# GpSimd instead of VectorE normalises the first graph's attention residual

## The chip, the cores and the metric

The kernel runs on the 8 cores of one Trainium2 chip. The batch of 16 graphs is cut into 8 pairs, so each core computes two graphs, called graph 0 and graph 1 here, and no core waits for another. The metric is the device time in microseconds (us) of the slowest core. A profiled execution also gives, for each core, the span from its first to its last instruction and the clock that TensorE was granted.

Each core has five engines with instruction streams of their own: TensorE (PE in the profile, its weight loads PEld), VectorE (DVE), ScalarE (ACT), GpSimd (POOL) and SyncE (SP), which issues the DMAs here. Within a stream, instructions start in order. Between streams only semaphores order them.

## The reference

Each graph has 512 nodes with 384 features and a weighted adjacency matrix. Cut to what matters:

```python
def _layernorm(x, axis=-1, eps=1e-05):
    m = jnp.mean(x, axis=axis, keepdims=True)
    v = jnp.var(x, axis=axis, keepdims=True)
    return (x - m) / jnp.sqrt(v + eps)

# first layer: attention with 12 heads of 32, masked by the adjacency
q, k, v = (split_heads(x @ W + b) for W, b in ((Wq, bq), (Wk, bk), (Wv, bv)))
scores = q @ k.T / sqrt(32) + beta * adj
probs = softmax(where(adj > 0, scores, -9e15))
x = _layernorm(x + merge_heads(probs @ v))          # the root is taken here

# second layer, twice over: h = x
u = (left = h @ (h @ W_left.T).T for j >= i, right = h @ (h @ W_right.T).T for j < i) / sqrt(384)
e = exp(u) * adj
h = relu(layer_norm(e / e.sum() @ (h @ W_lin.T + b_lin)) * a + b)
x = _layernorm(x + h)
```

The line marked "the root is taken here" is what the change touches, for graph 0: `(x - m) / sqrt(v + eps)` over 512 nodes of 384 features.

## The kernel before, in words

The 512 nodes of a graph lie in four tiles of 128 partitions. Attention is worked off in 6 groups, three per graph, of 4 heads each. A group has 16 steps (4 heads by 4 tiles of queries), so the attention loop has 96 steps, numbered T = 0 to 95; `at(4, 5)` is T = 4 x 16 + 5 = 69. In each step TensorE computes one 128x512 block of scores (L481); VectorE adds the mask and keeps the row's least value (`mask`, L1058); ScalarE takes the exponential (L821); four steps later TensorE transposes that block (L488), and VectorE or ScalarE, in turn, copies the transposed block out of PSUM (`copy_pT`, L1067 on VectorE, L829 on ScalarE). Half a group of probabilities is multiplied by the values in one run of 32 short matmuls (L504).

The second layer of graph 0 begins inside this loop, since graph 0's attention is done after group 2. The order is written out by hand in tables of step numbers:

- After the third group of graph 0, GpSimd adds the attention to the input (`y[0]`, the add now at L1569) and raises `y_ready`.
- VectorE gathers mean and variance of the four tiles in steps 63 to 67 (`moments0`, `mean_var0`, L1093 and L1098) and raises `mv_done`.
- GpSimd, which waits for that in `inverse_std0`, adds epsilon (L1462) and takes the power -1/2 (L1464), and raises `rstd_done`.
- VectorE, in step `DVE_NORM0` = 69, waits for `rstd_done` and writes the four tiles (y - mean) x rstd in place (`layernorm0`, L1104), and raises `x1_ready`. In the loop this stands behind the mask of step 69 and ahead of the mask of step 70.
- TensorE, in steps 71, 73 and 75 (`PE_FEATURES0`), transposes `y[0]` for the second layer, one block of 128 features a step (`features`, L616). The first of the three waits for `x1_ready`; each later one waits until VectorE has read the one before out of the PSUM bank (`feature_lo`, L1128), which itself follows ScalarE's rounded copy (`feature_hi`, L846).
- From step 77 on TensorE computes the projections of the second layer (`side`, L640) beside the last attention steps.

Behind `inverse_std0(0)` GpSimd has `layer_weight_lo(2)` (L1469), whose operand ScalarE writes in step 82, then the corrections of the adjacency's diagonal blocks. Graph 1's residual is normalised later, by VectorE, by the same `layernorm0`.

Of the kernel before, what the change touches and what calls it, by code (L numbers as in the profile page):

```python
# [30 lines left out]
NT = N // P  # L31
# [47 lines left out]
def build(nc, ctx, x, xT, adj, adjT, Wq, bq, Wk, bk, Wv, bv, beta, WT_left, WT_right, WT_lin, b_lin, ln_a, ln_b,  # L79
# [13 lines left out]
    def over(*generations):  # L93
# [24 lines left out]
    stats, mv = sb("stats", [P, NT, 6]), sb("mv", [P, NT, 2])  # L118
    var_e, rstd = sb("var_e", [P, NT]), sb("rstd", [P, NT])
# [8 lines left out]
    y = [sb(f"y{u}", [P, NT, D]) for u in range(NB)]  # L128
# [90 lines left out]
    y_ready, bn_done, mv_done, var_done, rstd_done, x1_ready = (  # L219
        sem("y_ready"), sem("bn_done"), sem("mv_done"), sem("var_done"), sem("rstd_done"), sem("x1_ready"))  # L220
# [795 lines left out]
    def _(dve):  # L1016
# [84 lines left out]
        def layernorm0(u):  # L1101
            dve.wait_ge(rstd_done, u + 1)
            for n in range(NT):
                last = nc.vector.tensor_scalar(y[u][:, n, :], y[u][:, n, :], mv[:, n, 0:1], rstd[:, n:n + 1],  # L1104
                                               ALU.subtract, ALU.mult)
            last.then_inc(x1_ready, 1)
# [199 lines left out]
        for T in range(TILES):  # L1306
            G, t = divmod(T, SUBS)
            mask(T)
            if T == 0:
                picked(*PICKED_BY_DVE[-1])  # L1310
            if T == W_V[1]:
                first_lo(w_v, wv_stage, slice(0, D), 1.0, wv_hi, wv_lo)
            if T in DVE_V0:
                if T == DVE_V0[0]:
                    dve.wait_ge(bv_loaded, 16)
                attention_value(0, DVE_V0.index(T))
            if T % 2 == 0 and T >= HG:
                copy_pT(T - HG)
            if T in DVE_V:
                attention_value(1, DVE_V.index(T))  # L1320
            for group, tile in LO_Q.items():
                if T == tile:
                    part_lo(group, ps_w[0], q_hi, bq_col, q_part, q_stacked, q_lo)
            for group, tile in LO_K.items():
                if T == tile:
                    part_lo(group, ps_w[1], k_hi, bk_col, k_part, k_stacked, k_lo)
            if t == DVE_INVERT and G:
                invert(G - 1)
            if T in PE_O:
                normalise(G - 1)  # L1330
            if T in DVE_MOMENTS0:
                moments0(0, DVE_MOMENTS0.index(T))
            if T == DVE_MOMENTS0[-1] + 1:
                mean_var0(0)
            if T == DVE_NORM0:
                layernorm0(0)
            if T in PE_FEATURES0:
                feature_lo(0, PE_FEATURES0.index(T))
            if T - 3 in PE_SIDES0:
                side_lo(0, DC + PE_SIDES0.index(T - 3))  # L1340
# [97 lines left out]
    def _(pool):  # L1438
# [21 lines left out]
        def inverse_std0(u):  # L1460
            pool.wait_ge(mv_done, u + 1)
            nc.gpsimd.tensor_scalar(var_e[:, :], mv[:, :, 1], EPS, None, ALU.add).then_inc(var_done, 1)  # L1462
            pool.wait_ge(var_done, u + 1)
            nc.gpsimd.tensor_tensor(rstd[:, :], var_e[:, :], half_neg[:, :], ALU.pow).then_inc(rstd_done, 1)  # L1464

        def layer_weight_lo(n):
            w = weights[n % 3]
            pool.wait_ge(wl_hi, n + 1)
            nc.gpsimd.tensor_tensor(w[:, 1, :, :], stages[n % 2], w[:, 0, :, :].bitcast(F32),  # L1469
                                    ALU.subtract).then_inc(wl_lo, 1)  # L1470
# [98 lines left out]
        nc.gpsimd.tensor_tensor(y[0][:, :, :], att[:, :, :], y[0][:, :, :], ALU.add).then_inc(y_ready, 1)  # L1569
        layer_weight_lo(1)  # L1570
        inverse_std0(0)
        layer_weight_lo(2)
        pool.wait_ge(masks_ready, 3)
        diagonals(0)
# [61 lines left out]
```

## Time and profile before

| | us |
|---|---|
| median of 3 runs | 330.26 |
| lowest and highest of them | 329.5, 330.97 |
| the profiled execution | 332.48 |
| its slowest core's span (core 2) | 330.8 |
| its other cores' spans | 326.2 to 328.5 |

The engines of the slowest core, from the page of the profile (busy us, share of the span, instructions):

```
PE 304.1 (92%) x1956; PEld 255.4 (77%) x1956; DVE 243.1 (73%) x582; ACT 191.0 (58%) x407; POOL 114.5 (35%) x122
```

The time of an execution is that of its slowest core, some 1.7 us above the span (332.48 against 330.8). The granted clock of TensorE is given as a share of 2.4 GHz: 1.00 is that level, 0.50 is 1.2 GHz, and values between are means over a stretch that holds both. The cores run the same program, but they differ in when the clock falls, and so in their spans.

### The profile page before, as it was taken

The numbers are of one execution on the slowest core, as the hardware profiler recorded it, in microseconds if no ns is written. First come the engines' busy times: TensorE is split into PE (matmuls) and PEld (weight loads), VectorE is DVE, ScalarE is ACT, GpSimd is POOL, SyncE is SP. The second block draws the span as 40 slices with busy tenths as digits, with TensorE's granted clock in tenths as the row PEclk, the third lists the DMA queues.
The fourth block names the chain that finished last, engine by engine and source line by source line (L and its number), as shares of the span: only waits on it lengthen the run. The fifth ranks groups of instructions, "written<-read, shape, count | busy, mean of one in ns | idle before, by whom it ended". The sixth has DMA issues, their size and how long they took to land.

```text
span 330.8 us, 5700 instructions; the slowest of 8 cores (326.2 to 330.8 us)
## 1 busy us (share of the span) xinstructions
PE 304.1 (92%) x1956; PEld 255.4 (77%) x1956; DVE 243.1 (73%) x582; ACT 191.0 (58%) x407; POOL 114.5 (35%) x122
## 2 busy tenths in 40 slices
PE   1979999999999979899999999999999999899980
PEld 0768977877787646687779968998799998798970
DVE  2796677988978796876756993568855587689885
ACT  4475888888978976688741554037420274114564
POOL 6099249940000920035040901930033000455054
PEclk9997999999999969999999999999999999999995
DMA  6825744794422249000029200100000000000013
GB/s 142 236 90 133 199 123 104 199 265 99 103 66 67 54 89 317 17 3 1 3 37 248 90 2 0 69 4 1 0 2 0 2 0 1 0 2 1 2 48 143
DMA packets 17772, 24.49 MB, mean 74 GB/s; under 512 B 3280, under 2 KB 10960, under 8 KB 17744
## 3 DMA queue, kind: packets, MB, share of 16 engines
q1 hardware_dynamic: 17744, 24.13, 26.8%
q8 instruction: 16, 0.26, 0.3%
q14 instruction: 12, 0.10, 0.1%
HBM read 14.95 MB, written 1.57 MB: 50 GB/s over the span
## 4 chain that ended last, share of the span: by engine, by line
PE 66%; DVE 14%; issue 5%; POOL 4%; ACT 4%; DMA 4%; SPq 1%; POOLq 0%; DVEq 0%; ACTq 0%
PE bank L640 13%; PE bank L488 12%; PE bank L665 7%; PE bank L709 7%; PE bank L504 7%; PE bank L456 5%; PE bank L481 5%; PE bank L691 4%; PE bank L463 3%; DMA bias<-in_adj 3%; DVE sm L1058 1%; DVE z L1237 1%; DVE pT L1067 1%; DVE stats L1093 1%; POOL weights L1559 1%
## 5 line engine op out<-in xcount | busy, mean ns | idle before, releaser
L821 ACT ACTIVATE sm<-sm,least 128x512 f32<-128x512 f32 x96 | 69.4, 723 | 15.5 <-DVE least L1058 14.6
L1058 DVE CUSTOM_DVE_ANT_0 sm<-bank,bias 128x512 f32<-128x512 f32 x96 | 65.3, 684 | 14.0 <-PE bank L481 13.2
L488 PE MATMUL bank<-ident,sm 128*128 128x128 f32 x384 | 59.9, 280 | 4.1 <-DVE pT L1067 3.8
L488 PEld LDWEIGHTS bank<-ident,sm 128*128 128x128 f32 x384 | 46.8, 143 | 20.1 <-issue 7.7
L1067 DVE COPY pT<-bank 128x512 f32<-128x512 f32 x48 | 32.9, 686 | 13.9 <-PE bank L488 13.9
L456 PE MATMUL bank<-xs,weights 128*128 128x512 f32 x108 | 34.4, 438 | 8.7 <-ACT xs L794 6.7
L481 PE MATMUL bank<-k_stack,q_stack 96*128 96x512 f32 x96 | 42.1, 439 | 0.0
L829 ACT COPY pT<-bank 128x512 f32<-128x512 f32 x48 | 27.7, 577 | 16.3 <-PE bank L488 15.9
L1491 POOL TENSOR_TENSOR m_ends<-m_left 128x384 f32<-128x384 f32 x4 | 4.1, 1024 | 81.7 <-DVE m_right L1134 81.7
L640 PE MATMUL bank<-xs,weights 128*128 128x512 f32 x108 | 29.8, 408 | 1.1 <-DVE m_left L1134 0.6
L456 PEld LDWEIGHTS bank<-xs,weights 128*128 128x128 f32 x108 | 20.7, 206 | 12.8 <-issue 5.3
L1469 POOL TENSOR_TENSOR weights<-x_raw,weights 128x1152 fp32r<-128x1152 f32 x3 | 8.0, 2677 | 60.6 <-ACT weights L839 60.6
L709 PE MATMUL bank<-vals,e_part 128*128 128x386 f32 x144 | 26.2, 340 | 1.3 <-DVE z L1219 1.3
L709 PEld LDWEIGHTS bank<-vals,e_part 128*128 128x128 f32 x144 | 25.5, 189 | 1.9 <-DVE z L1219 1.6
L640 PE MATMUL bank<-hT,weights 128*128 128x512 f32 x108 | 25.8, 395 | 0.8 <-DVE m_left L1134 0.6
L504 PE MATMUL bank<-pT,v 128*32 128x256 f32 x384 | 24.8, 401 | 0.0
L640 PEld LDWEIGHTS bank<-hT,weights 128*128 128x128 f32 x108 | 19.9, 188 | 6.0 <-DVE m_left L1134 1.0
L640 PEld LDWEIGHTS bank<-xs,weights 128*128 128x128 f32 x108 | 18.7, 189 | 4.7 <-DVE m_left L1134 1.0
L862 ACT CAST vals<-bank 128x384 fp32r<-128x384 f32 x12 | 5.7, 479 | 26.8 <-PE bank L665 13.5
L866 ACT ACTIVATE e_row<-e_row 128x512 f32<-128x512 f32 x16 | 10.1, 632 | 19.0 <-DVE e_row L1163 18.8
L504 PEld LDWEIGHTS bank<-pT,v 128*32 128x32 f32 x384 | 11.7, 114 | 10.9 <-issue 4.2
L481 PEld LDWEIGHTS bank<-k_stack,q_stack 96*128 96x128 f32 x96 | 18.5, 193 | 2.0
(172 smaller groups left out, 602.5 us busy)
## 6 DMA issues: line engine op xcount, KB each, us to landing
q_stack<-q_hi_part SPq DMA_DIRECT2D x40, 64.0 KB, 2.0
k_stack<-k_hi_part SPq DMA_DIRECT2D x40, 64.0 KB, 2.0
aT<-in_adjT SPq DMA_DIRECT2D x2, 1024.0 KB, 7.9
x_raw<-in_xT SPq DMA_DIRECT2D x6, 256.0 KB, 3.8
y<-in_x SPq DMA_DIRECT2D x2, 768.0 KB, 8.2
q_stack<-q_lo_part SPq DMA_DIRECT2D x20, 64.0 KB, 2.0
bias<-in_adj SPq DMA_DIRECT2D x1, 1024.0 KB, 5.4
k_stack<-k_lo_part SPq DMA_DIRECT2D x16, 64.0 KB, 2.0
```

The costliest lines, as they stand in the source:

```text
L456: last = nc.tensor.matmul(to[:, :], w[:, s, h, c * P:(c + 1) * P], xs[:, t, h, :], start=(part == order[0] and h == 0), stop=(part == orde ...
L481: nc.tensor.matmul(ps_s[T % 3][:, :], q_stack[G % 3][:, j, n * P:(n + 1) * P], k_stack[G % 3][:, j, :], start=True, stop=True).then_inc(s_ ...
L488: last = nc.tensor.transpose(ps_t[T % 2][:, m * P:(m + 1) * P], sm[:, T % RING, m * P:(m + 1) * P], ident[:, :])
L504: last = nc.tensor.matmul(ps_o[j * HD:(j + 1) * HD, 2 * h * P:(2 * h + 2) * P].rearrange("p (a q) -> p a q", a=2), v_sb[group_graph(G)][:, ...
L640: last = nc.tensor.matmul(ps_p[bank(k, r)][:, :], w[:, s, h, c * P:(c + 1) * P], hT[k % 2][:, t, h, :], start=(part == 0 and h == 0), stop ...
L665: last = nc.tensor.matmul(value_bank(k, n)[:, 0:D], hT[k % 2][:, s, h, n * P:(n + 1) * P], w[:, t, h, :], start=(n_mm == 1), stop=(n_mm == ...
L691: last = nc.tensor.matmul(to[:, lo:hi], m[:, s, h, t * P:(t + 1) * P], hT[k % 2][:, q, h, lo:hi], start=(n_mm == 1), stop=(n_mm == 9))
L709: last = nc.tensor.matmul(to[:, 0:HW], e_rows[:, s, t, n * P:(n + 1) * P], values[:, q, t, :], start=(n_mm == 1), stop=(n_mm == 3 * NT))
L821: nc.scalar.activation(tile, tile, ACT.Exp, bias=least[:, T % RING:T % RING + 1], scale=-1.0, accum_out=sums[G % 2][:, n, j:j + 1]).then_i ...
L829: nc.scalar.copy(pT[:, phase_buffer(T), j, :, :], ps_t[1][:, :].rearrange("p (m q) -> p m q", m=NT)).then_inc(pt_odd, 1)
L1058: nc.vector.tensor_tensor_reduce(out=sm[:, T % RING, :], in0=ps_s[T % 3][:, :], in1=bias[u][:, t // HG, :], scale=1.0, scalar=BIG, op0=ALU ...
L1067: nc.vector.tensor_copy(pT[:, phase_buffer(T), j, :, :], ps_t[0][:, :].rearrange("p (m q) -> p m q", m=NT)).then_inc(pt_even, 1)
```

## The change

VectorE's call of `layernorm0(0)` in step 69 is removed. GpSimd, directly behind `inverse_std0(0)`, waits for its own `rstd_done` and issues four instructions with the same operands and the same two operations, one per tile; the last raises `x1_ready`. Nothing else is changed: `layernorm0(1)` stays on VectorE.

```diff
             if T == DVE_MOMENTS0[-1] + 1:
                 mean_var0(0)
-            if T == DVE_NORM0:
-                layernorm0(0)
             if T in PE_FEATURES0:
                 feature_lo(0, PE_FEATURES0.index(T))
...
         layer_weight_lo(1)
         inverse_std0(0)
+        pool.wait_ge(rstd_done, 1)
+        for n in range(NT):
+            last = nc.gpsimd.tensor_scalar(y[0][:, n, :], y[0][:, n, :], mv[:, n, 0:1], rstd[:, n:n + 1], ALU.subtract, ALU.mult)
+        last.then_inc(x1_ready, 1)
         layer_weight_lo(2)
         pool.wait_ge(masks_ready, 3)
         diagonals(0)
```

VectorE's stream around step 69 before. The rows named ISA are the masks (L1058 writes `sm`, then `least`), and L1104 is the normalisation:

```order
L1067 COPY pT<-bank 128x512 [waits pv_done,t_done]
L1058 ISA sm,least<-bank,bias 128x512 [waits t_done,s_done]
L1058 ISA least 128x1
L1104 TENSOR_SCALAR y<-y,mv,rstd 128x384 [waits rstd_done]
L1104 TENSOR_SCALAR y<-y,mv,rstd 128x384 x3
L1058 ISA sm,least<-bank,bias 128x512 [waits t_done,s_done]
L1058 ISA least 128x1
L1067 COPY pT<-bank 128x512 [waits pv_done,t_done]
```

In the changed kernel the two rows of L1104 are gone, and the mask of step 70 follows that of step 69 directly. GpSimd's stream at the same place, before:

```order
L1569 TENSOR_TENSOR y<-att,y 128x1536 [waits xn_loaded,normed]
L1469 TENSOR_TENSOR weights<-stage,weights 128x1152 [waits wl_hi]
L1462 TENSOR_SCALAR var_e<-mv 128x4 [waits mv_done]
L1464 TENSOR_TENSOR rstd<-var_e,half_neg 128x4 [waits var_done]
L1469 TENSOR_TENSOR weights<-x_raw,weights 128x1152 [waits wl_hi]
```

And in the changed kernel, where the line numbers are two less up to the new line 1572:

```order
L1567 TENSOR_TENSOR y<-att,y 128x1536 [waits xn_loaded,normed]
L1467 TENSOR_TENSOR weights<-stage,weights 128x1152 [waits wl_hi]
L1460 TENSOR_SCALAR var_e<-mv 128x4 [waits mv_done]
L1462 TENSOR_TENSOR rstd<-var_e,half_neg 128x4 [waits var_done]
L1572 TENSOR_SCALAR y<-y,mv,rstd 128x384 [waits rstd_done]
L1572 TENSOR_SCALAR y<-y,mv,rstd 128x384 x3
L1467 TENSOR_TENSOR weights<-x_raw,weights 128x1152 [waits wl_hi]
```

The four instructions stand between the root and the next weight split; TensorE's, ScalarE's and SyncE's streams are the same in both kernels.

## Rows read from the trace of the kernel before

**Rows 1.** Spans and mean granted clock of five of the eight cores.
```profile
core 0: 326.7 us, clock 0.990
...
core 2: 330.8 us, clock 0.974
core 3: 326.8 us, clock 0.987
core 4: 328.5 us, clock 0.979
...
core 6: 327.1 us, clock 0.987
```

**Rows 2.** Page, the chain that ended last: shares of the span by engine.
```profile
PE 66%; DVE 14%; issue 5%; POOL 4%; ACT 4%; DMA 4%; SPq 1%; POOLq 0%; DVEq 0%; ACTq 0%
```

**Rows 3.** Timeline of core 2: start us, us, instruction [idle before it <-releaser].
```profile
121.33 1.05 POOL L1464 TENSOR_TENSOR rstd<-var_e,half_neg 128x4 f32<-128x4 f32 x1
...
122.34 3.48 PE L504 MATMUL bank<-pT,v 128*32 128x256 f32 x32
...
122.64 1.65 DVE L1104 TENSOR_SCALAR y<-y,mv,rstd 128x384 f32<-128x384 f32 x4
...
126.92 0.60 PE L616 MATMUL bank<-ident,y 128*128 128x128 f32 x4
...
128.98 0.66 PE L616 MATMUL bank<-ident,y 128*128 128x128 f32 x4
```

**Rows 4.** Timeline of core 0, the same stretch.
```profile
118.80 1.05 POOL L1464 TENSOR_TENSOR rstd<-var_e,half_neg 128x4 f32<-128x4 f32 x1
120.10 1.65 DVE L1104 TENSOR_SCALAR y<-y,mv,rstd 128x384 f32<-128x384 f32 x4
121.81 0.66 PE L616 MATMUL bank<-ident,y 128*128 128x128 f32 x4
124.94 0.66 PE L616 MATMUL bank<-ident,y 128*128 128x128 f32 x4 [0.49 <-DVE xs L1128]
```

**Rows 5.** Timeline of core 4, the same stretch.
```profile
118.95 1.05 POOL L1464 TENSOR_TENSOR rstd<-var_e,half_neg 128x4 f32<-128x4 f32 x1
119.96 3.58 PE L504 MATMUL bank<-pT,v 128*32 128x256 f32 x32
122.55 0.72 ACT L821 ACTIVATE sm<-sm,least 128x512 f32<-128x512 f32 x1 [1.35 <-DVE least L1058]
124.64 0.60 PE L616 MATMUL bank<-ident,y 128*128 128x128 f32 x4
```

**Rows 6.** Timeline of core 3, the same stretch.
```profile
118.63 1.05 POOL L1464 TENSOR_TENSOR rstd<-var_e,half_neg 128x4 f32<-128x4 f32 x1
122.93 0.60 PE L616 MATMUL bank<-ident,y 128*128 128x128 f32 x4
```

**Rows 7.** GpSimd's groups by form, core 2: busy us, mean ns | idle before.
```profile
L1453 POOL TENSOR_SCALAR bias_t<-bias 128x512 f32<-128x512 f32 x7 | 13.5, 1935 | 11.4 <-DMA bias<-in_adj 10.8 <-POOL bias L1458 0.2
L1455 POOL TENSOR_SCALAR bias<-bias,beta_neg 128x512 f32<-128x512 f32 x7 | 11.0, 1574 | 0.7
L1458 POOL TENSOR_TENSOR bias<-bias,bias_t 128x512 f32<-128x512 f32 x7 | 9.0, 1284 | 0.6
L1547 POOL TENSOR_SCALAR tri_up<-tri_low 128x128 f32<-128x128 f32 x1 | 0.3, 297 | 0.1
```

**Rows 8.** Stretches of core 4: busy us (x) by engine, PEclk, DMA share, GB/s.
```profile
112.00:116.00 4.00, 2.60 (x18) 1.91 (x16) 4.00 (x12) 2.66 (x6) 1.94 (x1) 1.00 0.42 103
116.00:120.00 4.00, 2.90 (x15) 2.18 (x17) 4.00 (x15) 3.19 (x10) 1.28 (x2) 0.56 0.34 82
120.00:124.00 4.00, 4.00 (x38) 1.88 (x38) 2.51 (x8) 2.01 (x5) 0.00 (x1) 0.58 0.76 155
124.00:128.00 4.00, 3.49 (x27) 2.75 (x25) 3.35 (x8) 2.99 (x8) 0.00 (x0) 1.00 0.99 301
```

**Rows 9.** The same stretches of core 0, and a later one of core 2.
```profile
116.00:120.00 4.00, 2.92 (x38) 2.05 (x42) 4.00 (x15) 3.19 (x10) 1.28 (x2) 1.00 0.37 86
120.00:124.00 4.00, 3.57 (x33) 2.42 (x26) 3.57 (x11) 2.65 (x7) 0.00 (x0) 1.00 0.90 217
...
137.00:180.00 43.00, 42.67 (x340) 34.14 (x330) 28.21 (x67) 26.76 (x62) 11.87 (x17) 1.00 0.20 47
```

**Rows 10.** GpSimd's own steps around the root, timeline of core 2.
```profile
121.02 0.23 POOL L1462 TENSOR_SCALAR var_e<-mv 128x4 f32<-128x4 f32 x1 [4.72 <-DVE mv L1098]
...
145.71 2.67 POOL L1469 TENSOR_TENSOR weights<-x_raw,weights 128x1152 fp32r<-128x1152 f32 x1 [23.33 <-ACT weights L839]
```

## The prediction, as it was put on record before the changed kernel ran

> **What bounds the kernel now.** I read the spans and clocks first, then the chain of waits, then the timeline around the changed place on several cores, because the cores differ there, and last GpSimd's groups by form for a price. The spans [rows 1] say that one core, core 2, ran 2.3 us behind the next slowest, core 4 (330.8 against 328.5), at the lowest clock (0.974). The execution took 332.48, 1.7 above its span; 328.5 + 1.7 = 330.2 is nearly the median of the runs, 330.26, so cores like core 4 stand for an ordinary run, and core 2 for a poor one. The chain [rows 2] is TensorE's for 66%, and behind the changed place it is almost unbroken: between 137 and 180 us TensorE is busy 42.67 of 43 us [rows 9]. There is no slack there in which a late start could be made good, so what the change does to the moment at which TensorE gets past its feature transposes (L616, steps 71 to 75) it does to the end.
>
> The moment itself: the root is ready on GpSimd at 119.85 on core 0, 120.00 on core 4, 122.38 on core 2 and 119.68 on core 3 (start plus 1.05). TensorE starts the first L616 at 121.81, 124.64, 126.92 and 122.93 [rows 3 to 6]. So from the root to the transposes there lie
>
> - core 0: 1.96 us. VectorE's four instructions end at 120.10 + 1.65 = 121.75, and L616 follows 0.06 later. Here the normalisation is the last thing awaited.
> - core 3: 3.25 us, core 4: 4.64 us, core 2: 4.54 us. VectorE is through at 124.29 on core 2, yet TensorE comes to L616 only at 126.92, since its product with the values (L504) takes 3.48 us there and 3.58 us on core 4, at the lower clock. The normalised tiles lie ready 2.6 us before anyone reads them.
>
> Core 1 has the pattern of core 0, core 6 that of core 3, and cores 5 and 7 that of core 4. The slower cores are those with the slack.
>
> **What the change removes.** VectorE loses four instructions in a row, 1.65 us [rows 3, 4]. What stood behind them was the mask of step 70, whose exponential ScalarE awaited for 1.35 us on core 4 [rows 5]. On cores 2 and 4 this was hidden: TensorE was still in L504 when that exponential ended (122.55 + 0.72 against 119.96 + 3.58 = 123.54), so removing it gains about nothing. On core 0, VectorE's backlog shows between the first and the second L616: 124.94 - 121.81 = 3.13 us, where core 2, whose VectorE had caught up, takes 128.98 - 126.92 = 2.06. The change gives core 0 up to 3.13 - 2.06 = 1.07 us back, but later than the wait that it adds.
>
> **What it adds.** Four instructions on GpSimd behind the root, each 128x384, float32, in place, subtract and multiply with two operands per partition. The trace has no such form, so I bound one of them.
>
> - From below, L1547: 128x128, multiply and add with two constants, 297 ns [rows 7]. Three times the columns is at most 3 x 297 = 0.89 us, and less if part of the 297 is fixed: were half of it, 0.15 + 3 x 0.15 = 0.59. It is the only row of some width with two arithmetic operations, but it has no operand per partition.
> - The nearest in operands is L1455, one multiplication by an operand per partition: 1574 ns for 512 columns, 1.18 for 384. The nearest in number of operations is L1453, a compare and a multiplication: 1935 ns, so 1.45 for 384. Scaling by columns takes the fixed part down too, so both are a little low.
> - From above, two passes of L1455's price: 2 x 1.18 = 2.36.
>
> I take 1.5 us, by L1453 and a little for the two operands; both L1453 and L1455 ran seven times at steady durations, while L1547 is one small instruction. Four are 6.0 us. Before them is GpSimd's wait for its own semaphore, 0.08 us (end of L1462 at 121.25, start of L1464 at 121.33 [rows 3, 10]), and behind them TensorE's, 0.06 as on core 0. From root to L616 that is 6.14 us.
>
> The Trainium skill ("GPSIMD Engine Reference", Engine selection) holds that two-input work is about twice as slow on GpSimd as on VectorE but one-input work roughly at line rate. An estimate by that page is 384 elements at 1.2 GHz, 0.32 us, and a dispatch, so under 0.6 us each. L1455 is one-input work and took 1574 ns, far from line rate, and longer than the two-input L1458 at 1284; only L1547 bears the rule out. If it held for the new instructions, the sum would be about 2.4 us, which is the first rival.
>
> **The sum by core.** Delay of L616 is 6.14 less the gap before: core 2, 6.14 - 4.54 = 1.60; core 4, 1.50; core 3, 2.89; core 0, 4.18 less the 1.07 that VectorE gives back, 3.11. New spans: core 2, 332.4; core 4, 330.0; core 3, 329.7; core 0, 329.8; core 6 like core 3, 327.1 + 2.9 = 330.0. The cores move together, and the slowest moves by 1.5 to 1.6, not by the 3 to 4 us which a look at core 0 alone would give. Against the profiled execution's 332.48 the sum is 334.1; against the median 330.26 it is 331.8.
>
> **The clock.** On core 4 TensorE was busy 2.60 of 4 us between 112 and 116 and then ran at 0.56 and 0.58 for 8 us; core 0 kept 1.00 [rows 8, 9]. That cost is in the gaps: from the root to the second L616 core 0 took 5.09 us, core 4 (its second L616 is 2.05 behind the first) 6.69, so 1.6 more. The change adds an idle stretch on TensorE right behind this: 1.5 us on core 4, and some 4 to 5 us on core 0 (from about 121.5 to 126.0). Core 0 will likely fall, which is 1.6 on top of 3.11 at worst, 326.7 + 4.7 = 331.4; core 4 may fall a second time within its steps 71 to 76, at up to 1.6. The time is the slowest core's, so a fall on any of the later ones counts. I take 0.7, a little under half of 1.6.
>
> The Trainium skill ("TensorE: Matmul & The Clock Gate", Part 1) says that throttling is the default and that activity releases it, so that idleness brings the lower level back. Core 4's fall behind its thin stretch agrees; core 0, thin as well at 2.92 of 4, did not fall, so the trace leaves the moment open. Left out, the forecast would be 331.8; with a full fall 333.4.
>
> What else is queued behind the new instructions: on GpSimd, the weight split L1469, which idled 23.33 us for ScalarE until 145.71 [rows 10]. The new work ends on core 2 at about 128.5, 17 us before. It delays nothing there. VectorE's masks read one operand from PSUM and one from SBUF beside them, as they did beside L1453 and L1455, which kept their steady times; I charge nothing.
>
> Forecast: 330.26 + 1.55 + 0.7 = 332.5.
>
> **The rivals.**
>
> 1. Not slower: GpSimd runs the pair fast. The place is the wait of L616, the price 4 x d + 0.14, and it decides at the slack of cores 2 and 4: with 4.54 us there, d up to 1.10 costs those cores nothing. With L1547's 0.59 to 0.89 the root-to-L616 time is 2.5 to 3.7 us; cores 0 and 1 move by 0.5 to 1.7 less 1.07, the slow ones not at all, 330.2. At L1455's 1.18 it is 4.86 and slow cores lose 0.3: 330.6. For it: L1547, and that steady times for L1453 may be the compare's. Against: L1455, plain multiplication, is slow as well. Chance 0.28.
> 2. A full fall of the clock on a late core, with d as forecast: 330.26 + 1.6 + 1.6 = 333.4. For it: thin stretches fell on six of eight cores just before. Against: cores 2 and 4 are at 1.00 again with work behind and ahead. Chance 0.15.
> 3. The pair costs two passes, d = 2.2 to 2.4: root to L616 9.6 us, 9.6 - 4.6 = 5.0, so 335.3. For it: operands per partition seem dear. Against: L1453 does two operations for only 0.36 us more than L1455's one. Chance 0.11.
> 4. Faster: VectorE's relief closes idle gaps, TensorE keeps its clock on cores that fell, and GpSimd is as fast as in rival 1: 1.07 back at most, 329.2. Against: the falls come at 116 to 118, ahead of the changed place. Chance 0.04.
>
> **How the numbers follow.** The forecast's case has the rest, 0.42, with its own range of 331.4 to 333.3. Within 0.5% of 330.26 (328.6 to 331.9; a measurement of this kernel can tell about that much from no change) lie rival 1 and a quarter of the forecast's case: 0.28 + 0.10 = 0.38. Slower: 0.32 + 0.15 + 0.11 = 0.58. Faster 0.04. The range that leaves 2 in 10 out, most of rival 3 above and rival 4 with the low part of rival 1 below, is 330.0 to 334.8.
>
> **What would show it.** In the profile of the changed kernel: line 1572 on GpSimd with a mean near 1.5 us for each (0.5 to 0.9 is rival 1, over 2 rival 3); the first L616 about 6.1 us behind the end of the root on every core, with an idle stretch of TensorE or its weight loads ahead of it put down to GpSimd; 2.06 us to the second L616 on cores that had 3.13; stretches between 120 and 132 us with a clock under 1.00 where there was none for the clock term; and TensorE still full from the projections on, shifted as a whole. The prediction is wrong if L616 doesn't wait for GpSimd, or if it waits and the span doesn't move by as much.

## The result, and the profile after

The changed kernel took 333.15 us (median of 4 runs, 332.64 to 333.87). The kernel before took 329.88 beside it (4 runs, 329.27 to 330.97). The ratio is 1.0088 with a 95% interval of 1.0058 to 1.0117, so it is slower by 0.9%, about 3 us. The forecast was 332.5, 2.2 us slower, with a range of 330.0 to 334.8. In a few executions of some kernels the cores of one die show a lower clock and the time is some per cent longer; medians below count them, while ratios, intervals and means over runs leave them out.

The page of the changed kernel's profile, its chain of waits (shares of the span, by engine and by line):

```profile
PE 64%; DVE 14%; POOL 7%; issue 5%; ACT 4%; DMA 4%; SPq 1%; POOLq 0%; DVEq 0%; ACTq 0%
PE bank L640 13%; PE bank L488 11%; PE bank L665 7%; PE bank L709 7%; PE bank L504 6%; PE bank L456 5%; PE bank L481 5%; PE bank L691 4%; PE bank L463 3%; DMA bias<-in_adj 3%; POOL y L1572 2%; DVE z L1237 1%; DVE sm L1058 1%; PE bank L616 1%; DVE stats L1093 1%
```

Against [rows 2], GpSimd has grown from 4% to 7% of the chain, at the cost of TensorE, and the new line 1572 alone holds 2%. The new line by itself, on the slowest core (duration of one in ns, least, median and most; then who waited):

```profile
L1572 POOL TENSOR_SCALAR y<-y,mv,rstd x4: 1647/1652/1656, 120.5 to 125.4; 128x384 f32<-128x384 f32 x4
  PEld bank L616: 5.0, 1
  PE bank L616: 4.8, 1
```

Each instruction takes 1.65 us, where 1.5 was forecast, and TensorE stands still for 4.8 us for them (on cores 3 and 4, which came to the wait later, for 3.4). The timeline of cores 0 and 4 (start us, us, instruction, idle before it and who ended it), which answers to [rows 4, 5]. Core 0 first:

```profile
117.62 1.05 POOL L1462 TENSOR_TENSOR rstd<-var_e,half_neg 128x4 f32<-128x4 f32 x1
118.79 6.54 POOL L1572 TENSOR_SCALAR y<-y,mv,rstd 128x384 f32<-128x384 f32 x4
125.39 1.12 PE L616 MATMUL bank<-ident,y 128*128 128x128 f32 x4 [4.77 <-POOL y L1572]
128.66 0.60 PE L616 MATMUL bank<-ident,y 128*128 128x128 f32 x4
...
134.18 0.98 PE L640 MATMUL bank<-xs,weights 128*128 128x512 f32 x3 [0.49 <-DVE xs L1128]
```

And core 4:

```profile
118.63 1.05 POOL L1462 TENSOR_TENSOR rstd<-var_e,half_neg 128x4 f32<-128x4 f32 x1
119.79 6.54 POOL L1572 TENSOR_SCALAR y<-y,mv,rstd 128x384 f32<-128x384 f32 x4
126.39 0.66 PE L616 MATMUL bank<-ident,y 128*128 128x128 f32 x4 [3.35 <-POOL y L1572]
129.39 1.06 PE L616 MATMUL bank<-ident,y 128*128 128x128 f32 x4
```

The root ends at 118.67 and 119.68; the first L616 follows 6.72 and 6.71 us later. On all eight cores it is 6.71 to 6.73, where the kernel before had 1.96 to 4.74. GpSimd's completion now sets this moment everywhere, whatever TensorE's clock was. The stretches of core 4 (us; busy of PE, PEld, DVE, ACT, POOL; clock; DMA) answer to [rows 8]:

```profile
120.00:124.00 4.00, 3.04 (x41) 1.77 (x33) 1.93 (x7) 2.16 (x6) 4.00 (x3) 0.99 0.82 180
124.00:128.00 4.00, 1.61 (x10) 1.44 (x10) 0.30 (x1) 0.92 (x2) 2.34 (x2) 0.87 0.97 306
128.00:132.00 4.00, 4.00 (x25) 3.68 (x24) 3.10 (x8) 3.44 (x9) 0.00 (x0) 0.71 0.67 239
```

Between 124 and 128 us TensorE (busy 1.61 of 4), VectorE (0.30) and ScalarE (0.92) idle together. VectorE cannot use the time that it was given, for its masks need scores that TensorE issues behind the wait. And between 128 and 132 the clock is at 0.71, where core 4 had 1.00 before, as its stretch for TensorE alone shows (busy, clock, DMA):

```profile
128.00:132.00 4.00, 3.53 (x25) 1.00 0.81 270
```

On all eight cores of the changed kernel the clock falls in one or both of the stretches 124 to 128 and 128 to 132, to 0.50 to 0.74 in the lower of them; in the kernel before only core 2 had less than 1.00 there (0.81).

A ledger that holds on nearly all cores: from the first projection (L640) of graph 0 to the end of the span it is 195.5 us (195.4 to 195.7 on the sixteen cores of the two kernels). Core 0 before: root 119.85, L640 11.36 later, span 326.7; core 0 after: root 118.67, L640 15.51 later, span 329.7. A few cores of later runs need up to 0.9 more. So the change's cost on a core is read from one number, root to first L640: 11.36 to 13.07 us before, 15.31 to 15.79 after.

### The profile page after: what moved, and what is told of

It is laid out like the page before. It is cut to its first block, busy times and chain, and to the rows that moved or that the text cites. A ratio compares the mean times of both kernels' runs of the same rounds, so it can differ in the third digit from the quotient of the medians.

```text
span 331.6 us, 5700 instructions; the slowest of 8 cores (329.0 to 331.6 us)
## 1 busy us (share of the span) xinstructions
PE 300.6 (91%) x1956; PEld 253.9 (77%) x1956; DVE 241.1 (73%) x578; ACT 191.1 (58%) x407; POOL 120.9 (36%) x126
## 4 chain that ended last, share of the span: by engine, by line
PE 64%; DVE 14%; POOL 7%; issue 5%; ACT 4%; DMA 4%; SPq 1%; POOLq 0%; DVEq 0%; ACTq 0%
PE bank L640 13%; PE bank L488 11%; PE bank L665 7%; PE bank L709 7%; PE bank L504 6%; PE bank L456 5%; PE bank L481 5%; PE bank L691 4%; PE bank L463 3%; DMA bias<-in_adj 3%; POOL y L1572 2%; DVE z L1237 1%; DVE sm L1058 1%; PE bank L616 1%; DVE stats L1093 1%
## 5 line engine op out<-in xcount | busy, mean ns | idle before, releaser
L1058 DVE CUSTOM_DVE_ANT_0 sm<-bank,bias 128x512 f32<-128x512 f32 x96 | 65.2, 684 | 13.0 <-PE bank L481 12.2
L456 PE MATMUL bank<-xs,weights 128*128 128x512 f32 x108 | 33.7, 430 | 8.9 <-ACT xs L794 7.1
L640 PE MATMUL bank<-xs,weights 128*128 128x512 f32 x108 | 29.8, 408 | 1.1 <-DVE m_left L1134 0.6
L640 PE MATMUL bank<-hT,weights 128*128 128x512 f32 x108 | 25.7, 394 | 0.9 <-DVE m_left L1134 0.6
L640 PEld LDWEIGHTS bank<-hT,weights 128*128 128x128 f32 x108 | 19.9, 188 | 6.0 <-DVE m_left L1134 1.0
L504 PE MATMUL bank<-pT,v 128*32 128x256 f32 x384 | 23.2, 382 | 0.0
L640 PEld LDWEIGHTS bank<-xs,weights 128*128 128x128 f32 x108 | 18.7, 189 | 4.7 <-DVE m_left L1134 1.0
```

Of the source, the lines that this page charges most:

```text
L456: last = nc.tensor.matmul(to[:, :], w[:, s, h, c * P:(c + 1) * P], xs[:, t, h, :], start=(part == order[0] and h == 0), stop=(part == orde ...
L504: last = nc.tensor.matmul(ps_o[j * HD:(j + 1) * HD, 2 * h * P:(2 * h + 2) * P].rearrange("p (a q) -> p a q", a=2), v_sb[group_graph(G)][:, ...
L640: last = nc.tensor.matmul(ps_p[bank(k, r)][:, :], w[:, s, h, c * P:(c + 1) * P], hT[k % 2][:, t, h, :], start=(part == 0 and h == 0), stop ...
L1058: nc.vector.tensor_tensor_reduce(out=sm[:, T % RING, :], in0=ps_s[T % 3][:, :], in1=bias[u][:, t // HG, :], scale=1.0, scalar=BIG, op0=ALU ...
```

## The experiments

Theories. **Late tiles**: all of the loss is the tiles' late arrival at L616, and what VectorE is spared is worth little. **Slack**: GpSimd's time costs nothing up to what a core had between root and L616, and one for one beyond. **Clock**: part of the loss is TensorE's lower level behind the stall. **Form**: GpSimd's 1.65 us is the price of this pair of operations, not of the amount of data. All times in this section stand beside runs of the kernel before on the same chip, of 330.12 (17 runs), 330.01 (23 runs) or 330.2 us (27 runs). What a core does around the change is read from one profiled execution of each kernel.

### The relief without the wait

This kernel leaves out graph 0's normalisation, so its output is not the reference's, and only its times are used. What differs from the changed kernel, excerpt:

```diff
-        pool.wait_ge(rstd_done, 1)
-        for n in range(NT):
-            last = nc.gpsimd.tensor_scalar(y[0][:, n, :], ...)
-        last.then_inc(x1_ready, 1)
...
-                pe.wait_ge(x1_ready, k + 1)
+                pe.wait_ge(x1_ready if k else rstd_done, 1)
...
```

> Graph 0's attention residual is not normalised by anyone: VectorE's four instructions are gone, GpSimd has none in their place, and TensorE's first L616 waits for the root alone. It shows what the relief of VectorE is worth without the wait. Theory 'late tiles' (all of the change's loss is the wait of L616, on most cores VectorE was hidden behind L504 anyway): 329.9 to 330.3 where few cores fall to the lower clock late, at best 1.1 us below the kernel before, so 328.8 to 330.0. Rival 'VectorE was the bound': over 2 us faster, below 328.

Measured: 329.82 us, ratio 0.9995 (0.9970 to 1.0019). Core 3, whose clock had not fallen (left out: VectorE has no L1104 for graph 0):

```profile
118.55 1.05 POOL L1462 TENSOR_TENSOR rstd<-var_e,half_neg 128x4 f32<-128x4 f32 x1
121.37 0.60 PE L616 MATMUL bank<-ident,y 128*128 128x128 f32 x4
123.42 0.65 PE L616 MATMUL bank<-ident,y 128*128 128x128 f32 x4
...
129.69 0.96 PE L640 MATMUL bank<-xs,weights 128*128 128x512 f32 x3 [0.49 <-DVE xs L1128]
```

Root to L640 is 129.69 - 119.60 = 10.09, which is 1.27 less than a full-clock core of the kernel before (11.36). On cores 1 and 4, at the low clock, it is 12.98 and 13.01, where cores 4, 5 and 7 of the kernel before had 12.96 to 13.07: nothing. So the relief is worth 1.3 us on cores at the full clock and nothing on those at the low one. Six of the eight had a fallen clock between 116 and 124 us, and the slowest core's time does not move. Even a GpSimd that took no time would have won nothing that can be measured.

### The wait without the relief

What differs from the kernel before, excerpt:

```diff
+        pool.wait_ge(rstd_done, 1)
+        for n in range(NT):
+            last = nc.gpsimd.tensor_scalar((m_ends + h_ends)[n]..., y[1][:, n, :], mv[:, n, 0:1], rstd[:, n:n + 1], ALU.subtract, ALU.mult)
+        last.then_inc(x1_ready, 1)
...
-                pe.wait_ge(x1_ready, k + 1)
+                pe.wait_ge(x1_ready, k + 2)
...
```

> VectorE normalises as in the kernel before. GpSimd does the same four instructions behind the root as in the changed kernel, but from the other graph's tiles into scratch, and TensorE's first L616 waits for both. It is the wait without the relief. Theory 'late tiles': the same stall and the same end as the changed kernel, 333.2 within 0.5, root to first L616 6.7 us. Rival 'relief counts': slower than the changed kernel by about 1.1 us, 334.2.

Measured: 333.88 us, ratio 1.0099 (1.0071 to 1.0127); root to L616 6.80 to 6.82 us. It is the changed kernel's loss, with 0.5 us more (333.88 - 330.12 = 3.76 against 333.15 - 329.88 = 3.27; the intervals overlap). Core by core the difference is 0.1 us: cores with the full stall have 15.87 to 15.89 from root to L640, where five of the changed kernel's six have 15.78 or 15.79, and 0.09 of it is the later L616. So behind the stall the relief is worth nothing, and the wait by itself gives the loss. Core 0 shows something else:

```profile
120.21 3.38 POOL L1574 TENSOR_SCALAR m_ends<-y,mv,rstd 128x384 f32<-128x384 f32 x2
120.35 2.46 DVE L1104 TENSOR_SCALAR y<-y,mv,rstd 128x384 f32<-128x384 f32 x4
123.58 3.28 POOL L1574 TENSOR_SCALAR h_ends<-y,mv,rstd 128x384 f32<-128x384 f32 x2
```

VectorE's four take 2.46 us here and 1.65 in [rows 4], with GpSimd at work beside them; GpSimd's first two take 0.1 longer than its last two. The Trainium skill ("SBUF — State Buffer", Who interferes with whom) says that VectorE's `tensor_scalar` can enter a mode that shares GpSimd's ports, and that then one of the two blocks. The trace agrees that the two disturb each other, 0.8 us in all, mostly at VectorE's cost. It does not show a block for the whole instruction: VectorE's four took 0.72, 0.47, 0.69 and 0.81 us, where in the kernel before each took 0.48, and the first two ended at 121.47, inside GpSimd's first instruction of about 1.7 us. The changed kernel avoids it, since VectorE then runs only masks and copies out of PSUM, and GpSimd's time is steady at 6.54 to 6.56 on all cores.

### The stall filled with work that nobody reads

What differs from the changed kernel:

```diff
+            if k == 0 and c == 0:
+                pe.wait_ge(k_lo, GROUPS)
+                for n in range(26):
+                    nc.tensor.transpose(feature_bank(k, c)[:, 0:P], ident[:, :], ident[:, :])
             if c == 0 and layer(k) == 0:
                 pe.wait_ge(x1_ready, k + 1)
```

> The changed kernel, with 26 transposes of the identity issued by TensorE into the still unused bank just ahead of its wait for GpSimd's tiles, so that the stall is filled with work that nobody reads and that ends before the tiles come (26 x about 0.14 = 3.6 us of a stall of 3.4 to 4.8). Theory 'clock': the granted clock stays at 1.00 behind the stall, the first to the second L616 takes 2.06 us instead of 3.0 to 3.5, and the time falls by 1.0 to 1.5 us, to about 332.0. Rival 'wait alone': the clock plays no part in the end, 333.2 as the changed kernel.

Measured: 333.31 us, ratio 1.0095 (1.0066 to 1.0124): no gain in the time. By core it did what was meant. Core 1, the stretches first:

```profile
124.00:128.00 4.00, 2.44 (x19) 2.06 (x19) 1.18 (x2) 1.77 (x4) 1.45 (x1) 1.00 0.81 222
128.00:132.00 4.00, 3.14 (x22) 2.18 (x20) 3.37 (x10) 3.20 (x8) 0.00 (x0) 1.00 0.12 42
```

And its timeline, where L604 is the filling, which took 3.00 us and left 1.94 idle:

```profile
120.56 3.00 PE L604 MATMUL bank<-ident 128*128 128x128 f32 x26
125.50 0.66 PE L620 MATMUL bank<-ident,y 128*128 128x128 f32 x4 [1.94 <-POOL y L1576]
127.56 0.66 PE L620 MATMUL bank<-ident,y 128*128 128x128 f32 x4
...
133.84 0.96 PE L644 MATMUL bank<-xs,weights 128*128 128x512 f32 x3 [0.49 <-DVE xs L1132]
```

The clock stays at 1.00 behind the stall on all eight cores, the second transposes follow the first after 2.06 us, and root (118.78) to L640 (here L644) is 15.06, where the changed kernel's cores with the full stall had 15.78 or 15.79 (core 0: 15.51). So the clock's fall costs 0.5 to 0.7 us on such a core, and 0.3 on a core like 3 or 4, which stalled for 3.4 us (15.31). But on cores 0, 4 and 6, whose clock had fallen before the stall, TensorE came late, and the filling itself outlasted the wait (root to L616 7.36 to 7.58, to L640 15.64 to 15.86). The slowest core gained nothing. The same with a shorter filling:

```diff
-                for n in range(26):
+                for n in range(14):
```

> As the kernel with the filled stall, with 14 transposes of the identity instead of 26, so that they end before the tiles come also on the cores that reached the stall late. Theory 'clock worth 0.7 at most': root to first L616 6.72 on all cores, to the first projection 15.1 where the clock stays at 1.00 instead of 15.3 to 15.8, so 332.6, 0.5 below the changed kernel. Rival 'the clock falls all the same, since 14 leave 3 us idle': 15.3 to 15.8 and 333.2.

Measured: 333.35 us, ratio 1.0085 (1.0062 to 1.0109). The transposes came in time everywhere, and six cores had 15.04 to 15.07 from root to L640; on cores 1 and 3 the clock fell all the same, with 3.3 us left idle, and they had 15.51 and 15.78. The mean from root to L640 over the cores fell from 15.6 to 15.2, yet the time did not. In the profiled execution four cores lost 0.5 to 0.8 further on (core 0: 120.41 + 15.07 + 195.5 = 331.0, but its span is 331.8), for a reason that no run here isolates, and the slowest core was core 1, whose clock fell. The cost of the clock behind the stall is shown on cores, at 0.3 to 0.7 us; in the kernel's time it could not be shown.

### What GpSimd's forms cost

Sixteen instructions on scratch, behind the root, where GpSimd idles and no other engine waits for it. What differs from the kernel before, excerpt:

```diff
+        for r in range(2):
+            nc.gpsimd.tensor_scalar(t4[0], src[:, 0, :], mv[:, 0, 0:1], rstd[:, 0:1], ALU.subtract, ALU.mult)
+            nc.gpsimd.tensor_scalar(t4[1], src[:, 1, :], mv[:, 0, 0:1], None, ALU.subtract)
+            nc.gpsimd.tensor_scalar(t4[2], src[:, 2, :], 0.5, 2.0, ALU.subtract, ALU.mult)
+            nc.gpsimd.tensor_scalar(t4[3], src[:, 3, :], 0.5, 2.0, ALU.mult, ALU.add)
...
```

> The kernel before with sixteen instructions for GpSimd alone, in its idle stretch behind the root, on scratch: subtract and multiply with two operands per partition on 384 columns (1.65 us in the changed kernel), one subtraction with one such operand, subtract and multiply with constants, multiply and add with constants, one multiplication with a constant, the first and the fourth on 128 columns, and a copy. Theory 'operations': the price goes with the number of operations, constants or not: two 1.4 to 1.65, one 1.18, copy below 0.9. Rival 'operands per partition': constants take 0.6 to 0.9 whatever their number, operands per partition 1.2 and 1.65. If 'subtract' by constants is slow and 'multiply and add' fast, it is the kind of operation. Time as before, 330, since nothing waits for it.

Measured (329.76 us in one run, as before), core 0, the second round:

```profile
128.44 1.64 POOL L1579 TENSOR_SCALAR m_ends<-y,mv,rstd 128x384 f32<-128x384 f32 x1
130.06 1.24 POOL L1580 TENSOR_SCALAR m_ends<-y,mv 128x384 f32<-128x384 f32 x1
131.28 1.50 POOL L1581 TENSOR_SCALAR h_ends<-y 128x384 f32<-128x384 f32 x1
132.75 0.52 POOL L1582 TENSOR_SCALAR h_ends<-y 128x384 f32<-128x384 f32 x1
133.35 1.18 POOL L1584 TENSOR_SCALAR m_ends<-y 128x384 f32<-128x384 f32 x1
```

Subtract and multiply take 1.50 with constants and 1.64 with operands per partition; multiply and add with constants take 0.52; a single multiplication by a constant takes 1.18, more than twice the pair. Neither the number of operations nor the kind of operand decides between fast and slow. On 128 columns subtract and multiply with operands took 0.80, multiply and add with constants 0.30; a copy of 384 took 0.50. The second round is shown because the first runs beside VectorE's four normalisations, which took 2.38 us there. The same kernel with other forms:

```diff
+            nc.gpsimd.tensor_scalar(t4[0], src[:, 0, :], rstd[:, 0:1], mv[:, 0, 0:1], ALU.mult, ALU.add)
+            nc.gpsimd.tensor_scalar(t4[1], src[:, 1, :], mv[:, 0, 0:1], rstd[:, 0:1], ALU.add, ALU.mult)
+            nc.gpsimd.tensor_scalar(t4[2], src[:, 2, :], rstd[:, 0:1], mv[:, 0, 0:1], ALU.mult, ALU.subtract)
+            nc.gpsimd.tensor_scalar(t4[3], src[:, 3, :], rstd[:, 0:1], 2.0, ALU.mult, ALU.add)
...
```

> As the kernel of the forms, with other forms on GpSimd's scratch, all on 384 columns: multiply then add with two operands per partition; add then multiply; multiply then subtract; multiply by an operand and add a constant; the same with the constant 0; compare and multiply with constants; multiply and multiply with constants; and a product of two tiles. The first kernel of forms gave 0.51 us for multiply and add with constants, 1.50 for subtract and multiply with constants, 1.65 with operands. Theory 'one fast pair': multiply then add has a body of its own and takes 0.5 to 0.7 whatever its operands, every other pair 1.45 to 1.65. Rival 'constants': only with two constants is it fast, and with operands per partition it takes about 1.65.

Measured (330.47 us in one run), core 0, the second round:

```profile
126.91 0.66 POOL L1579 TENSOR_SCALAR m_ends<-y,rstd,mv 128x384 f32<-128x384 f32 x1
127.56 0.66 POOL L1580 TENSOR_SCALAR m_ends<-y,mv,rstd 128x384 f32<-128x384 f32 x1
128.20 1.66 POOL L1581 TENSOR_SCALAR h_ends<-y,rstd,mv 128x384 f32<-128x384 f32 x1
129.84 0.58 POOL L1582 TENSOR_SCALAR h_ends<-y,rstd 128x384 f32<-128x384 f32 x1
```

Multiply then add, add then multiply, and multiply twice (0.51 with constants) are fast: 0.66 with two operands per partition. Multiply then subtract is slow, 1.66, as is compare and multiply with constants, 1.50; a product of two tiles took 1.00. Both theories on record had a part wrong: the fast body is not of one pair, but of pairs of multiplications and additions, constants or not. Each operand per partition adds 0.07 (0.51, 0.58, 0.66 in the fast pairs; 1.50 and 1.64 in the slow one).

### The fast form in the kernel

What differs from the changed kernel, excerpt (a wait stands before each use of a result):

```diff
+        nc.gpsimd.tensor_scalar(mean_neg0[:, :], mv[:, :, 0], -1.0, None, ALU.mult).then_inc(shift0_done, 1)
         inverse_std0(0)
...
+        nc.gpsimd.tensor_tensor(shift0[:, :], mean_neg0[:, :], rstd[:, :], ALU.mult).then_inc(shift0_done, 1)
         for n in range(NT):
-            last = nc.gpsimd.tensor_scalar(..., mv[:, n, 0:1], rstd[:, n:n + 1], ALU.subtract, ALU.mult)
+            last = nc.gpsimd.tensor_scalar(..., rstd[:, n:n + 1], shift0[:, n:n + 1], ALU.mult, ALU.add)
```

> The changed kernel with the same normalisation written as y x rstd + (-mean x rstd): GpSimd negates the means before the root and multiplies them by it after, two small instructions, and the four large ones are multiply then add with two operands per partition. Theory 'one fast pair': 0.5 to 0.7 us for each of the four, root to first L616 2.7 to 3.3 us, which is under the 4.6 of the cores whose clock is low, and the time is that of the kernel before or of the kernel without any normalisation, 329.8 to 330.4. Rival 'constants': 1.65 each, 0.5 later than the changed kernel, 333.6.

Measured: 330.04 us, ratio 1.0011 (0.9991 to 1.0031). Core 0:

```profile
119.93 0.20 POOL L1576 TENSOR_TENSOR shift<-mean_neg,rstd 128x4 f32<-128x4 f32 x1
120.25 2.60 POOL L1579 TENSOR_SCALAR y<-y,rstd,shift 128x384 f32<-128x384 f32 x4
122.90 0.66 PE L618 MATMUL bank<-ident,y 128*128 128x128 f32 x4 [1.42 <-POOL y L1579]
```

The four take 2.60 us instead of 6.54, root to L616 is 3.05, and the whole loss is gone. It goes no further: root to L640 is 11.38 on a full-clock core, against 11.36 before, since L616 starts 1.09 later and its second block then follows 1.07 sooner (2.06 instead of 3.13); on core 1, at the low clock, it is 12.78.

### A dose in between

Tiles split between GpSimd and VectorE, two and two, then three and one. What differs in the first from the kernel before, excerpt (L616 waits for both engines):

```diff
-            for n in range(NT):
+            for n in range(0 if u else 2, NT):
                 last = nc.vector.tensor_scalar(y[u][:, n, :], ...)
...
+        for n in range(2):
+            last = nc.gpsimd.tensor_scalar(y[0][:, n, :], ..., ALU.subtract, ALU.mult)
```

> Tiles 0 and 1 normalised by GpSimd, 2 and 3 by VectorE, both at once; L616 waits for both. Theory 'slack': root to the end of GpSimd's two 3.3 to 3.4 us, so cores at the low clock with 4.6 us before L616 lose nothing, those at the full clock 1.4 less what VectorE gives back; the slowest core is as before or up to 0.5 later, 330.1 to 330.6. Rival 'every microsecond on GpSimd counts': half of the changed kernel's loss, 331.7. Side effect expected from the kernels so far: VectorE's two take longer beside GpSimd's, 1.2 to 1.6 us instead of 0.83.

Measured: 330.09 us, ratio 1.0010 (0.9987 to 1.0034): 3.46 us from root to L616 cost nothing that the time shows, and the rival's 331.7 is out. The mean over the cores' spans and the runs is 0.35 later (326.84 to 327.19), and root to L640 on full-clock cores is 11.79, 0.43 more. On core 5, with a low clock, L616 came at 4.53 without a wait for GpSimd. VectorE's two took 1.11 us beside GpSimd.

> Three tiles normalised by GpSimd, the fourth by VectorE. Root to first L616 0.1 + 3 x 1.64 = 5.1 us. Theory 'slack' (no loss up to the 4.6 us of the cores with the low clock, then one for one): slowest core 0.5 later than before, 330.6, up to 331.2 if the clock falls behind the stall; the mean over the cores' spans 1.5 later. Rival 'proportional' (each microsecond on GpSimd costs, 3.1 us for four tiles): 332.3.

Measured: 332.16 us, ratio 1.0052 (1.0032 to 1.0071), so 2.0 us later by the medians (1.7 by the ratio) and not the 0.4 to 1.0 of the theory; the rival's 332.3 is nearer. Core 7:

```profile
120.24 4.92 POOL L1574 TENSOR_SCALAR y<-y,mv,rstd 128x384 f32<-128x384 f32 x3
120.38 0.72 DVE L1104 TENSOR_SCALAR y<-y,mv,rstd 128x384 f32<-128x384 f32 x1
125.21 0.66 PE L616 MATMUL bank<-ident,y 128*128 128x128 f32 x4 [1.70 <-POOL y L1574]
```

The moment itself came as computed, 5.09 on all cores, and root to L640 was 13.42 to 13.88. The theory's baseline was wrong. Counted from the low-clock cores' 12.96, 13.42 is 0.5 late; counted from a full-clock core's 11.36 it is 2.1. The result, 2.0 in the time and 1.9 in the mean over the cores' spans (326.98 to 328.90), says that cores without the slack of [rows 5] have a part in the end. But proportionality, the rival, is out too: doses of 3.05, 3.46, 5.09 and 6.72 us gave 0.0, 0.1, 2.0 and 3.3 us by the medians (0.4, 0.3, 1.7 and 2.9 by the ratios).

The cores show it more sharply. On a full-clock core with these doses, and for 6.72 where the filled stall kept the clock, root to L640 is 11.38, 11.79, 13.42 and 15.05: always 8.33 us behind L616. The kernel before has 11.36 there, since VectorE's backlog cost it 1.07. So a full-clock core loses nothing up to 11.36 - 8.33 = 3.03 us, and one for one beyond. A core at the low clock has 12.96 = 4.64 + 8.32, and loses nothing up to its 4.64; core 5 with three tiles on GpSimd has 13.43 at 5.09. The slack theory holds core by core, with a knee of its own for each; its price for the kernel took the knee of the low-clock cores for all.

### The transposes one step later

What differs from the changed kernel:

```diff
-    PE_FEATURES0 = (at(4, 7), at(4, 9), at(4, 11))
+    PE_FEATURES0 = (at(4, 8), at(4, 10), at(4, 12))
```

> The changed kernel with the three blocks of transposes of the features one step later, in steps 72, 74 and 76 instead of 71, 73 and 75, on all engines. Theory 'head of the queue' (the stall costs because TensorE's attention steps stand behind the wait): one step of scores and transposes moves ahead of it, the stall shrinks from 4.8 to about 4 us, and about 0.7 us of 3 comes back, 332.5. Rival 'latency of the features': the chain from the tiles to the projections sets the end, nothing is gained, 333.2 or later.

Measured: 332.98 us, ratio 1.0088 (1.0065 to 1.0111), so no gain over the changed kernel in the time. The stall shrank as expected, from 4.77 to 3.96 us on cores with the full one, but root to L640 hardly did: on the seven cores whose clock fell behind the stall it is 15.16 to 15.73, about 0.1 less than on their like in the changed kernel. On core 0, whose clock was at 1.00 behind the stall, it is 14.46, 0.6 less than the 15.05 of the filled stall. For the time the rival was right; that the chain from tiles to projections is the reason is not shown, since core 0 did gain.

### Keeping the clock ahead of the change

What differs from the kernel before:

```diff
+            if T in (66, 68):
+                pe.wait_ge(k_lo, GROUPS)
+                for _ in range(8 if T == 66 else 7):
+                    nc.tensor.transpose(ps_p[1][:, 0:P], ident[:, :], ident[:, :])
             if T >= HG:
                 transpose_p(T - HG)
```

> The kernel before, with 8 and 7 transposes of the identity that nobody reads, in TensorE's idle gaps of steps 66 and 68, ahead of the place of the change. Theory 'slow cores are those whose clock fell at 116 to 118 us, behind a thin stretch': the clock stays at 1.00 on all cores, all show the 1.96 us from root to L616, and the slowest core loses its 1.6 us: 328.7. Rival 'the fall has another cause, or the filling delays the real work': 330.0 or later.

Measured: 329.86 us, ratio 0.9986 (0.9966 to 1.0007). Core 4, the stretches of [rows 8]:

```profile
112.00:116.00 4.00, 3.14 (x25) 2.46 (x24) 4.00 (x12) 3.08 (x8) 0.44 (x1) 1.00 0.43 105
116.00:120.00 4.00, 4.00 (x49) 2.62 (x48) 4.00 (x17) 3.15 (x8) 1.28 (x2) 1.00 0.73 198
```

TensorE was busier, and the clock stayed at 1.00 on all eight cores from 112 to 136 us; root to L616 is 1.96 or 1.97 and root to L640 11.37 or 11.38 on all of them. With the next kernel that makes 16 of 16 cores without a fall between 112 and 120 us, where without this filling 48 of the 96 cores of the twelve other profiled executions had one. So the thin stretch does bring the fall, on 2 to 6 of an execution's eight cores. But the slowest core gained 0.4 us in the mean of the runs (328.6 to 328.2), not 1.6, within the noise of the time. With every core at the full clock the latest still ends at 328.2 in the mean. The profiled execution shows why: the root itself comes at 118.5 on one core and at 120.6 on another, and cores 2 and 3 lose up to 0.9 further on, so that cores 3 and 6 both end at 327.5. Close behind the cores with a low clock there are cores that are late without one, which is the finding of the split into three and one from the other side.

The same filling in the kernel with the fast form:

> The same filling in the kernel that normalises on GpSimd by multiply then add (3.04 us from root to L616). Theory: with no clock fall to hide GpSimd's 3.04 us, cores take 11.37 us from the root to the projections as cores of the kernel before at full clock do (11.36), so 328.7, no better than the same filling in the kernel before. Rival: VectorE's relief now shows, 328.0.

Measured: 330.09 us, ratio 0.9996 (0.9979 to 1.0013); root to L640 11.37 to 11.39 on all cores. As expected by core, and again without a gain in the time. No kernel here beats the kernel before by more than its interval.

## Why the prediction was right or wrong, point by point

- **TensorE waits for GpSimd, and the delay passes to the end.** Right. The wait is in the trace with the new line's name, and the kernel with the wait alone loses as much as the changed kernel. Behind the wait TensorE is full again: on core 2 42.67 of 43 us between 137 and 180, the number of [rows 9].
- **The price of one instruction.** The choice between the bounds fell on the right row, L1453, but came out small: 1.5 chosen, 1.65 measured, and root to L616 6.72 instead of 6.14. A compare and a multiplication on 384 columns take 1.50 and not the scaled 1.45, and the two operands add 0.14 (1.50 to 1.64) where 0.05 was allowed. That a row of another pair was near is in part luck, for nothing in the prediction says why a compare should cost what a subtraction does. L1547, set aside as one small instruction, was an honest sample of a fast body, which the instruction does not use because it subtracts. The Trainium skill's rule ("GPSIMD Engine Reference", Engine selection) that one-input work runs roughly at line rate does hold for multiplications and additions (0.51 us for 384 columns with constants) but neither for a single multiplication (1.18) nor for the pair of this change. Rival 1's price was real, one edit away; rival 3's two passes are out.
- **The delay per core.** With 6.72 the table reads 2.1 for cores 2 and 4 and 4.8 less the give-back for core 0. Cores 0 and 1 gave 1.07 back only where the clock held: the second L616 came 2.05 to 2.06 behind the first in the split kernel and the fast form, but 3.27 to 3.47 in the changed kernel. And it was put down to the wrong cause: with VectorE's four instructions kept, L640 follows L616 by 9.06 us, and without them by 9.07, so behind so long a stall the late start alone lets VectorE catch up.
- **The slowest core moves least.** This is the step that failed, by its size. The slowest core did move less than the others: its span went from 328.6 (17 runs) or 328.2 (21 of the 23 runs) to 331.45 in the changed kernel's four runs, so by 2.85 to 3.2 us, and the mean over all cores from 326.9 to 330.4, by 3.5. But the prediction had 1.5 to 1.6, or 2.2 with its clock term. Of the rest, 0.58 is the mis-sized instruction. The other part is that it let the slowest core stay the slowest. The slack was there: in 24 of those 38 runs the slowest core had the clock of core 4, 0.974 to 0.979. In the profiled execution the best-clocked cores ended at 326.2 to 327.1, and 3.1 us added to that stayed below core 2. In the 38 runs, though, the latest of the cores with a clock of 0.983 or more ended at 327.6 in the mean, only 0.6 to 1.0 before the slowest of all. Such cores had 11.36 to 11.58 us from root to L640 and go to 15.3 to 15.8, so they move by 3.7 to 4.4 and come to 331.3 to 332.0. A low-clock core moves by 2.3 to 2.5 (13.0 to 15.3 or 15.5, by cores 2, 6 and 7 of the kernel with the wait alone) and comes to 330.5 to 331.1. An estimate from these: overtaking is worth some 0.4 to 0.9 us of the 331.45.
- **The clock.** A fall of 0.7 us was added. By core it was 0.5 to 0.7 where TensorE stalled 4.8 us and 0.3 where it stalled 3.4, so the amount was about right and the 1.6 of rival 2 too much. That it counts in the kernel's time was only argued, and two kernels that kept the clock did not show it.
- **No effect on GpSimd's later work.** The weight split again waits for ScalarE, on core 2 for 19.56 us until 146.58.
- **Faster.** Given 0.04, because the falls of the clock come ahead of the changed place. That held: with the relief alone six of eight cores still had their fall, and the time was 329.82, so there was nothing to gain at this place.
- **How near the number is.** 332.5 lies 0.65 below the measured 333.15, but the kernel before came out at 329.88 beside it and not at 330.26. The move was 3.3 us where 2.2 was forecast, so 1.0 was missed and 0.4 of that is hidden by the lower baseline.

What stays open is the division of the 3 us between late tiles and clock: the overtaking is worked out from spans and clocks of whole runs, since only profiled executions, one per kernel, show the stretch itself, and the two kernels with a filled stall did not end earlier.

## What to carry to other kernels

A wait that is hidden on some cores and exposed on others must be priced from many runs' spans and clocks, core by core, and the end taken anew over all cores: those without slack may overtake the slowest. An engine's price for an operation is best taken from a row with the same pair of operations: on GpSimd `(x - mean) * rstd` took 1.65 us for 384 columns, and `x * rstd + shift` 0.66. Moving work off a busy engine helps only if that engine was what the next one waited for at that place; here deleting the work altogether won nothing in the kernel's time.

## What the runs showed of the hardware that I had not expected

- GpSimd's `tensor_scalar` on 128x384 float32 took 0.51 to 0.66 us for pairs of multiplications and additions, and 1.50 to 1.66 for pairs with a subtraction or a compare. One operation alone (a multiplication by a constant, 1.18) is slower than the fast pair, and multiplying by an operand per partition and then adding a constant 0 took 0.58.
- VectorE's four normalisations stretched from 1.65 to 2.38, 2.46 and 2.60 us while GpSimd worked on tiles in SBUF; GpSimd lost about 0.1 us (its first two instructions 3.38 us, its next two 3.28).
- Transposes that nobody reads kept TensorE's clock at 1.00 between 112 and 120 us on 16 of 16 cores, where it fell on 48 of 96 without them, and bought no measurable time.
- A core lost nothing until the tiles came 3.03 us behind the root at the full clock, or 4.64 at the low one, and one for one from there where the clock held behind the wait.
